# Scores as one product of 128 columns, and six of eight spreads of v by DMA instead of TensorE

## The chip, the cores and the metric

One Trainium2 chip, all 8 cores. The program is the same on each core; a core works on 8 of the 64 sequences and talks to no other. The metric is the device time of the slowest core in microseconds. Times inside a profile are counted from the first instruction of the profiled execution on its slowest core, core 7.

## What is computed

Two layers on `x` (64 sequences of 64 tokens, 256 features), float32 throughout. Cut to what matters:

```python
# layer 0: cross attention, 32 query heads in 8 groups of key/value heads, head size 8
q = x @ Wq + bq;  k = ctx @ Wk + bk;  v = ctx @ Wv + bv
scores = einsum('bkgld,bksd->bkgls', q, k) / sqrt(8) + mask
out = einsum('bkgls,bksd->bkgld', softmax(scores), v)
x = layernorm(out @ Wo + bo + x) * gamma + beta

# layer 1: time mixing with a recurrent state of 8 x 8 for each of 32 heads
xn = layernorm(x);  sx = shift(xn) - xn
mixes = xn + sx * (maa + tanh((xn + sx*maa_x) @ w1) @ w2)        # five of them
w = exp(-exp(td + tanh(mix1 @ dw1) @ dw2))
r, k, v = mix3 @ Wr.T, mix0 @ Wk.T, mix2 @ Wv.T;  g = silu(mix4 @ Wg.T)
for t in range(64):                       # per head
    a = k_t[:, None] * v_t[None, :]
    out_t = r_t @ (u * a + s)
    s = a + w_t[:, None] * s
x = x + (groupnorm(out) * g) @ Wo.T
# and channel mixing
xn2 = layernorm(x);  sx2 = shift(xn2) - xn2
x = x + sigmoid((xn2 + sx2*mr) @ fr.T) * (square(relu((xn2 + sx2*mk) @ fk.T)) @ fv.T)
```

## The kernel before, in words

A core has two groups, `i` = 0 and 1, of 4 sequences (256 tokens, `TOK`; `CM` = 512 is two halves of 128 features by 256 tokens). Each group owns four of the eight PSUM banks. Every step is a small function that waits on semaphores and issues its instructions, and each of the five engines has a list of such calls, written out by hand: the engine goes through its list strictly in order, so the lists set what can run beside what. Group 1 runs some 20 to 30 us behind group 0, so that one engine's work on one group lies beside another's work on the other. In a call, the first number is the group; a second one is a sequence `b`, a half `m` of the tokens, a pair `d` of value columns or one of the five mixes.

*Scores.* `qk(i, b, gp)` makes 128 rows by 512 scores in one bank with two products of 64 stationary columns, one for each half of the bank's partitions; `softmax` on VectorE (L629, L633), `expo` on ScalarE (L865), transposes `tr` (L344), their copies `pt_ev` (L871), `pv`, the reciprocal of the sums `rcpf`, and `o_ev` follow. Then `wo`, `residual0`, layer norm 0 (`spread0`, `ugf` L669, `x0f` L675), layer norm 1 (`spread1`, `normal1`), the transposes `tr1` and `xn1f`, `shift1` (L692), `w1mm`, its tanh (`xxxe`, `xxxp`, `xxxf`), and the five mixes by `w2mm`.

*The recurrence.* `v1mm`, `k1mm` and `r1mm` are products of three mixes, and `v1f` (L984), `k1f` (L1002) and `r1f` (L1006) copy them from PSUM to SBUF. A head has 8 value columns. For column j, every partition of a head needs the same row of v: `vrep(i, d)` spreads two columns, 2d and 2d+1, over the partitions by two products with selecting matrices (`sel0`, `sel1`) into banks 2 and 3 of the group. `outer(i, d)` (L741) multiplies k into it, and `scan(i, d)` (L750) runs the recurrence over time for both columns. As the two banks hold only one pair, `vrep(i, d+1)` waits for `outer(i, d)`. GpSimd multiplies by r (`receivep`, L1162; the last pair of group 1 on VectorE, `receive`, L755), `acc` sums over a head on TensorE, `rk1f` (L1155), `rukmm` and `bonusf` (L735) add the bonus term, and `gmm`, `ge`, `gatep` (L1150), `gatef`, `ggate` make the gate. Then `squareg`, `varg`, `rsqrtg`, `xhgf`, `gate` (L768), `wo1`, `res2` (L772), layer norm 2 and channel mixing.

*Transfers.* SP's queue loads inputs and weights in the first third and stores four pieces at the end; nothing moves between.

Calls of TensorE and VectorE around the recurrence of group 0, as they stand in the lists:

```python
dec1(0); v1mm(0); k1mm(0); r1mm(0); tr1(1, 0); tr1(1, 1)
dec2(0); vrep(0, 0); w1mm(1); vrep(0, 1); gmm(0); w2mm(1, 0); w2mm(1, 1); vrep(0, 2); w2mm(1, 2)

normal1(1, 1); outer(0, 0); scan(0, 0); xxgp(1); xxxp(1); outer(0, 1); shift1(1); mixes(1, 0)
mixes(1, 1); outer(0, 2); ggate(0); mixes(1, 2); scan(0, 1); decp(1); outer(0, 3); scan(0, 2)
```

## Time and profile before

| | |
|---|---|
| time, median of 3 runs | 128.05 us (127.84 to 128.27) |
| the profiled execution's own time | 128.11 us |
| its span on the slowest core | 126.3 us (cores 125.7 to 126.3) |
| busy: TensorE, VectorE, ScalarE, GpSimd | 114.0, 95.7, 77.8, 58.9 us |
| granted TensorE clock | 2.4 GHz, all slices at full |
| DMA | 6.73 MB, 6.17 of it on SP's queue, nearly all in the first fifth of the span |

The time of a run is longer than the span by what lies around the first and the last instruction, 1.8 us. Busy times are sums over the whole span, in which stages with different limits follow each other; a matmul counts as busy while it is in the pipeline, so a busy TensorE is not one at its peak. The chain that ended last is on TensorE for 44% of the span, on VectorE for 33%, on DMA for 6% and on ScalarE for 5%.

### The profile page before, as it was taken

The page shows a single profiled execution, that of the slowest core. Times are in us where ns is not written, and L with a number is a line of the kernel's source. Part 1 is how long each engine was busy: PE and PEld are TensorE (multiplying, and loading weights), DVE is VectorE, ACT ScalarE, POOL GpSimd, SP SyncE. Part 2 cuts the span into 40 slices and gives each one's busy share as a digit, 9 for nine tenths or more (in the row PEclk, how much of TensorE's full clock was granted, in tenths as well). Part 3 has the DMA queues.
Part 4 walks back from the last instruction along what each step waited for, and adds up shares of the span by engine and source line. Part 5 has one row for each costly group of instructions (what it writes and reads, how often), then busy time and mean ns, then how long its engine had stood idle before and what let it go on. Part 6 is the DMA issues. An engine that isn't in the chain of part 4 may idle for free.

```text
span 126.3 us, 2491 instructions; the slowest of 8 cores (125.7 to 126.3 us)
## 1 busy us (share of the span) xinstructions
PE 114.0 (90%) x906; PEld 73.5 (58%) x906; DVE 95.7 (76%) x188; ACT 77.8 (62%) x198; POOL 58.9 (47%) x66
## 2 busy tenths in 40 slices
PE   6938999999999999989989987898999896999990
PEld 5635454535748657667856665484643542777870
DVE  0033687998859985298945999999999998899652
ACT  0407487939567697994874569675036804768980
POOL 8005853960000000049639698999999940000051
PEclk9999999999999999999999999999999999999999
DMA  1899898700000000000000000000000000000013
GB/s 55 216 269 271 192 299 310 303 8 5 0 3 3 5 0 5 0 0 5 0 0 0 3 0 0 5 0 0 0 0 3 0 3 5 0 0 0 0 42 125
DMA packets 3484, 6.73 MB, mean 53 GB/s; under 512 B 1040, under 2 KB 1936, under 8 KB 3216
## 3 DMA queue, kind: packets, MB, share of 16 engines
q1 hardware_dynamic: 2880, 6.17, 16.0%
q10 hardware_dynamic: 592, 0.41, 1.4%
q8 instruction: 7, 0.11, 0.4%
q14 instruction: 5, 0.04, 0.1%
...
## 4 chain that ended last, share of the span: by engine, by line
PE 44%; DVE 33%; issue 9%; DMA 6%; ACT 5%; SPq 1%; DVEq 0%
PE bank L279 38%; DVE wide L750 10%; DMA w_sb<-w 6%; DVE wide L741 5%; PE bank L344 5%; DVE stat L652 4%; DVE mid L669 2%; DVE mid L680 2%; DVE x L675 2%; DVE mid L646 1%; DVE mid L692 1%; DVE mid L772 1%; DVE stat L654 1%; DVE mid L786 1%; ACT wide L871 1%
## 5 line engine op out<-in xcount | busy, mean ns | idle before, releaser
L279 PE MATMUL bank<-mid,w_sb 128*128 128x256 f32 (+3 forms) x160 | 28.0, 357 | 2.7 <-issue 0.8
L279 PEld LDWEIGHTS bank<-mid,w_sb 128*128 128x128 f32 (+2 forms) x160 | 21.5, 183 | 9.4 <-issue 3.9
L1180 POOL TENSOR_TENSOR mid<-mid,xn 128x512 f32<-128x512 f32 x8 | 9.8, 1224 | 28.7 <-DVE mid L718 28.4
L750 DVE TENSOR_TENSOR_SCAN wide<-bank,wide 128x512 f32<-128x512 f32 x16 | 18.6, 1207 | 0.3
L279 PE MATMUL bank<-w_sb,mid 128*128 128x256 f32 x64 | 16.2, 388 | 0.9 <-DVE wide L741 0.6
L1162 POOL TENSOR_TENSOR wide<-small,wide 128x1024 f32<-128x1024 f32 x7 | 16.4, 2358 | 1.1 <-DVE wide L750 1.1
L279 PE MATMUL bank<-wide 128*64 128x512 f32 x64 | 16.0, 609 | 0.4 <-issue 0.4
L279 PEld LDWEIGHTS bank<-w_sb,mid 128*128 128x128 f32 x64 | 11.4, 190 | 4.8 <-issue 2.5
L629 DVE TENSOR_REDUCE mx<-bank 128x8 f32<-128x512 f32 x16 | 11.0, 686 | 3.3 <-PE bank L279 3.1
L633 DVE TENSOR_TENSOR wide<-bank,mx 128x512 f32<-128x512 f32 x16 | 11.1, 692 | 1.1
L865 ACT ACTIVATE wide<-wide 128x512 f32<-128x512 f32 x16 | 9.6, 628 | 3.5 <-DVE wide L633 3.4
L871 ACT COPY wide<-bank 128x512 f32<-128x512 f32 x16 | 9.3, 582 | 3.6 <-PE bank L344 3.5
L741 DVE TENSOR_TENSOR wide<-small,bank 128x1008 f32<-128x1008 f32 x8 | 9.5, 1192 | 2.6 <-PE bank L279 2.5
L1145 POOL TENSOR_TENSOR mid<-mid 128x256 f32<-128x256 f32 x3 | 2.2, 726 | 19.0 <-DVE mid L799 18.9
L279 PE MATMUL bank<-small,cst 32*128 32x512 f32 x32 | 9.9, 636 | 0.3 <-DVE wide L741 0.3
L344 PE MATMUL bank<-cst,wide 128*128 128x128 f32 x64 | 10.1, 283 | 0.0
L1074 POOL TENSOR_TENSOR wide<-small,cst 128x512 f32<-128x512 f32 x6 | 6.6, 1117 | 7.6 <-DMA cst<-consts 7.6
L344 PEld LDWEIGHTS bank<-cst,wide 128*128 128x128 f32 x64 | 6.9, 141 | 5.0 <-issue 3.7
L279 PE MATMUL bank<-wide,cst 128*32 128x128 f32 (+1 forms) x160 | 9.0, 338 | 0.1
L886 ACT ACTIVATE stat<-stat,eps 128x1 f32<-128x1 f32 x12 | 3.5, 295 | 8.5 <-DVE stat L654 8.5
L279 PE MATMUL bank<-small,w_sb 128*128 128x256 f32 (+1 forms) x24 | 6.0, 390 | 2.1 <-DMA w_sb<-w 2.1
L279 PEld LDWEIGHTS bank<-wide 128*64 128x64 f32 x64 | 3.6, 135 | 6.0 <-issue 4.2
...
## 6 DMA issues: line engine op xcount, KB each, us to landing
...
out<-mid SPq DMA_DIRECT2D x4, 128.0 KB, 1.8
...
```

The costliest lines, as they stand in the source:

```text
L279: return nc.tensor.matmul(out, lhsT, rhs, start=start, stop=stop, skip_group_check=True)
L344: last = nc.tensor.transpose(T[i]["bank"][2][:, p * P:(p + 1) * P], T[i]["prob"][b % 2][:, at:at + P], C["ident"])
L629: v.tensor_reduce(m, sc, AXX, ALU.max).then_inc(S["mx"], 1)
L633: v.tensor_tensor(t["prob"][b % 2][:, gp * GROUP:(gp + 1) * GROUP].rearrange("p (k s) -> p k s", k=KV), sc, m.unsqueeze(2).broadcast_to([P ...
L652: v.bn_stats(stats(T[i], k, m), tile(src, m)).then_inc(S[done], 1)
L741: v.tensor_tensor(columns(T[i]["a"], d)[:, :, :, 1:L], for_both_columns(T[i]["k1"])[:, :, :, 0:L - 1], columns(T[i]["vrep"][:, :], 0)[:, : ...
L750: v.tensor_tensor_scan(column(T[i]["a"], j), T[i]["bank"][0][:, :], column(T[i]["a"], j), 0.0, ALU.mult, ALU.add).then_inc(S["s"], 1)
L865: s.activation(probs, probs, ACT.Exp).then_inc(S["exp"], 1)
L871: s.copy(T[i]["probT"][b % 2][:, gp * GROUP:(gp + 1) * GROUP], T[i]["bank"][2][:, :]).then_inc(S["pt_ev"], 1)
L1074: g.tensor_tensor(T[i]["kbd"][:, b * GROUP:(b + 1) * GROUP].rearrange("p (k s) -> p k s", k=KV), T[i]["kT"][:, b * L:(b + 1) * L].unsqueez ...
L1162: g.tensor_tensor(a, for_both_columns(T[i]["r1"]), a, ALU.mult).then_inc(S["rsp"], 1)
L1180: g.tensor_tensor(seqs(T[i]["mix"][n]), seqs(T[i]["mix"][n]), now(T[i]["xn1"][:, :]), ALU.add)\
```

## The change

Four things. (1) The queries are laid out so that the 128 rows of one score bank are neighbours, and `qk` is one product of 128 stationary columns. (2) TensorE spreads only columns 0 and 1 of v (`vrep(i)`, now into banks 1 and 2). For columns 2 to 7, SP sends v's 16 rows of a column to a DRAM tensor, each row eight times (`send_v`), and brings two columns at a time back to all 128 partitions, into a new SBUF tile `vr` (`fetch_v`). (3) `outer(i, d)` for d > 0 waits for the fetch and reads k from bank 3, where `k1mm` left it, and v from `vr`; `gmm` and `r1mm`, which write banks 1 and 2, wait for the first outer product. (4) The lists of all engines are in a new order. The diff, cut to its core:

```diff
+SPREAD = HS - 2
-CONST = ["ident", "sum8", "mean8", "center8", "sel0", "sel1"]
+CONST = ["ident", "sum8", "mean8", "center8", "sel0"]
...
+        spread_v = nc.dram_tensor("spread_v", (GROUPS, P, SPREAD, CM), F32).ap()
...
-                         [("a", HS * CM), ("e", 2 * NB * (L + 1))])
+                         [("a", HS * CM), ("e", 2 * NB * (L + 1)), ("vr", SPREAD * CM)])
...
+        def queries(t, gp):
+            return t["q2"][0:64, 2 * gp * TOK:2 * (gp + 1) * TOK].rearrange("p (b h t) -> p b h t", b=NB, h=2)
...
+            def send_v(i, j):
+                row = 32 * (j % 4) + HEADS * (j // 4)
+                sp.wait_ge(S["v1"], i + 1)
+                sp.dma_start(spread_v[i].rearrange("(h r) j n -> h r j n", r=HS)[:, :, j - 2, :],
+                             T[i]["v1"][row:row + HEADS, :].unsqueeze(1).broadcast_to([HEADS, HS, CM]))\
+                    .then_inc(VW[i][j // 2], 16)
+            def fetch_v(i, d):
+                sp.wait_ge(VW[i][d], 32)
+                sp.dma_start(T[i]["vr"][:, 2 * (d - 1) * CM:2 * d * CM].rearrange("p (j n) -> p j n", j=2),
+                             spread_v[i][:, 2 * (d - 1):2 * d, :]).then_inc(VR[i][d], 16)
...
+            for i in range(GROUPS):
+                send_v(i, 2); send_v(i, 3); send_v(i, 4); send_v(i, 5); fetch_v(i, 1)
+                send_v(i, 6); send_v(i, 7); fetch_v(i, 2); fetch_v(i, 3)
             store(0, 0); store(0, 1); store(1, 0); store(1, 1)
...
-                for h in range(2):
-                    n = ((2 * gp + h) * NB + b) * L
-                    last = mm(t["bank"][gp][64 * h:64 * h + 64, :], t["q2"][:, n:n + L],
-                              t["kbd"][:, b * GROUP:(b + 1) * GROUP])
-                last.then_inc(S["qk_mm"], 1)
+                n = (gp * NB + b) * P
+                mm(t["bank"][gp][:, :], t["q2"][:, n:n + P], t["kbd"][:, b * GROUP:(b + 1) * GROUP])\
+                    .then_inc(S["qk_mm"], 1)
...
-            def vrep(i, d):
-                if d == 0:
-                    pe.wait_ge(S["v1"], i + 1)
-                    pe.wait_ge(S["k1"], i + 1)
-                    pe.wait_ge(S["r1"], i + 1)
-                else:
-                    pe.wait_ge(S["a"], PAIRS * i + d)
-                for h in range(2):
-                    j = 2 * d + h
-                    rows = slice(32 * (j % 4), 32 * (j % 4) + 32)
-                    last = mm(T[i]["vrep"][:, h * CM:(h + 1) * CM], C["sel0" if j < 4 else "sel1"][rows, :],
-                              T[i]["v1"][rows, :])
+            def vrep(i):
+                pe.wait_ge(S["v1"], i + 1)
+                pe.wait_ge(S["mixb"], 4 * (i + 1))
+                for j in range(2):
+                    rows = slice(32 * j, 32 * j + 32)
+                    last = mm(T[i]["vrep"][:, j * CM:(j + 1) * CM], C["sel0"][rows, :], T[i]["v1"][rows, :])
                 last.then_inc(S["vrep_mm"], 1)
...
             def r1mm(i):
-                pe.wait_ge(S["v1"], i + 1)
+                pe.wait_ge(S["a"], PAIRS * i + 1)
             def gmm(i):
+                pe.wait_ge(S["a"], PAIRS * i + 1)
...
             def outer(i, d):
                 dve.wait_ge(S["k1"], i + 1)
-                dve.wait_ge(S["vrep_mm"], PAIRS * i + d + 1)
-                v.tensor_tensor(columns(T[i]["a"], d)[:, :, :, 1:L], for_both_columns(T[i]["k1"])[:, :, :, 0:L - 1],
-                                columns(T[i]["vrep"][:, :], 0)[:, :, :, 0:L - 1], ALU.mult).then_inc(S["a"], 1)
+                if d == 0:
+                    dve.wait_ge(S["vrep_mm"], i + 1)
+                    k, v_spread = T[i]["k1"], columns(T[i]["vrep"][:, :], 0)
+                else:
+                    dve.wait_ge(VR[i][d], 16)
+                    k, v_spread = T[i]["bank"][3][:, :], columns(T[i]["vr"], d - 1)
+                v.tensor_tensor(columns(T[i]["a"], d)[:, :, :, 1:L], for_both_columns(k)[:, :, :, 0:L - 1],
+                                v_spread[:, :, :, 0:L - 1], ALU.mult).then_inc(S["a"], 1)
...
-            normal1(1, 1); outer(0, 0); scan(0, 0); xxgp(1); xxxp(1); outer(0, 1); shift1(1); mixes(1, 0)
+            normal1(1, 1); shift1(1); outer(0, 0); xxxp(1); scan(0, 0); outer(0, 1); mixes(1, 0); xxgp(1)
```

What moves in the lists, at the three places that matter below. First SP's queue after the last weights, in the changed kernel (`small0` and `small1` hold v, `wide0` and `wide1` hold `vr`; the number behind an x counts like neighbours):

```order
L254 DMA w1_sb<-w1 128x3072
L263 DMA spread_v<-small0 128x1x512 x4
L269 DMA wide0<-spread_v 128x1024
L263 DMA spread_v<-small0 128x1x512 x2
L269 DMA wide0<-spread_v 128x1024 x2
L263 DMA spread_v<-small1 128x1x512 x4
L269 DMA wide1<-spread_v 128x1024
L263 DMA spread_v<-small1 128x1x512 x2
L269 DMA wide1<-spread_v 128x1024 x2
L277 DMA out<-mid0 128x256 x2
```

Before, the stores to `out` followed the weights directly; now twelve sends and six fetches stand between, and group 1's sends stand behind group 0's last fetch.

Second VectorE from `normal1` of group 1 (L680) to the third outer product, before (L741 outer, L750 scan, L692 `shift1`, L698 the step of the tanhs, L718 mixes, L730 `ggate`):

```order
L680 TENSOR_SCALAR mid1<-x0_1,stat1 128x256 x2
L741 TENSOR_TENSOR wide0<-small0,bank2 128x16x63
L750 SCALAR_TENSOR_TENSOR wide0<-bank0,wide0 128x512 x2
L698 TENSOR_SCALAR mid1<-mid1 128x64
L698 TENSOR_SCALAR mid1<-mid1 128x256
L741 TENSOR_TENSOR wide0<-small0,bank2 128x16x63
L692 TENSOR_TENSOR mid1<-xn1_1 128x512
L718 SCALAR_TENSOR_TENSOR mid1<-bank5,vec_sb,mid1 128x256 x2
L718 SCALAR_TENSOR_TENSOR mid1<-bank6,vec_sb,mid1 128x256 x2
L741 TENSOR_TENSOR wide0<-small0,bank2 128x16x63
```

and in the changed kernel (L697, L763, L772, L709, L715 and L735 are the same steps):

```order
L697 TENSOR_SCALAR mid1<-x0_1,stat1 128x256 x2
L709 TENSOR_TENSOR mid1<-xn1_1 128x512
L763 TENSOR_TENSOR wide0<-small0,bank1 128x16x63
L715 TENSOR_SCALAR mid1<-mid1 128x256
L772 SCALAR_TENSOR_TENSOR wide0<-bank0,wide0 128x512 x2
L763 TENSOR_TENSOR wide0<-bank3,wide0 128x16x63
L735 SCALAR_TENSOR_TENSOR mid1<-bank5,vec_sb,mid1 128x256 x2
L715 TENSOR_SCALAR mid1<-mid1 128x64
L735 SCALAR_TENSOR_TENSOR mid1<-bank5,vec_sb,mid1 128x256 x2
L735 SCALAR_TENSOR_TENSOR mid1<-bank7,vec_sb,mid1 128x256 x2
L763 TENSOR_TENSOR wide0<-bank3,wide0 128x16x63
```

`shift1` of group 1 moved ahead of the first outer product, the step of its wide tanh ahead of the first scan, and the outer products from the second on read bank 3 and `wide0`, where they read `small0` and bank 2.

Third GpSimd from the memset of `e0f(0)` on, before (L1155 `rk1f`, L1162 `receivep`, L1150 `gatep`, L1168 and L1180 the adds of the mixes, L1087 `e0f`):

```order
L1087 MEMSET wide0 128x8
L1155 TENSOR_TENSOR small0<-small0 128x512
L1110 TENSOR_TENSOR wide0<-restr0,s0m0 128x64
L1178 TENSOR_TENSOR mid0<-mid0 128x512
L1180 TENSOR_TENSOR mid0<-mid0,xn1_0 128x512
...
L1162 TENSOR_TENSOR wide0<-small0,wide0 128x1024
L1087 MEMSET wide1 128x8
L1150 TENSOR_SCALAR small0<-small0 128x512
L1168 TENSOR_TENSOR mid1<-mid1,xn1_1 128x512
```

and in the changed kernel (L1108, L1201, L1199, L1171, L1189, L1176, L1183):

```order
L1108 MEMSET wide1 128x8
L1199 TENSOR_TENSOR mid0<-mid0 128x512
L1201 TENSOR_TENSOR mid0<-mid0,xn1_0 128x512
...
L1199 TENSOR_TENSOR mid0<-mid0 128x512
L1201 TENSOR_TENSOR mid0<-mid0,xn1_0 128x512
L1171 TENSOR_SCALAR small0<-small0 128x512
L1189 TENSOR_TENSOR mid1<-mid1,xn1_1 128x512
L1201 TENSOR_TENSOR mid1<-mid1,xn1_1 128x512 x2
L1176 TENSOR_TENSOR small0<-small0 128x512
L1183 TENSOR_TENSOR wide0<-small0,wide0 128x1024
```

`e0f` of group 1 (`wide1`) moved ahead of two mixes of group 0, and `rk1f(0)` and `receivep(0,0)` from ahead of `gatep(0)` to behind it and behind three adds of group 1.

## Rows read from the trace of the kernel before

**Rows 1.** Busy time of each engine by stretch: us, engines, clock, DMA share, GB/s

```profile
9.00:39.00 30.00, 29.56 (x280) 15.88 (x281) 22.42 (x37) 20.43 (x41) 12.52 (x18) 1.00 0.49 151
67.50:103.00 35.50, 32.95 (x192) 19.78 (x191) 34.71 (x40) 19.07 (x47) 32.88 (x26) 1.00 0.01 1
```

**Rows 2.** Timeline, 14 to 19 us, TensorE: start, us, engine, line, operation

```profile
14.36 1.99 PE L279 MATMUL bank<-small,w_sb 128*128 128x256 f32 x8
16.19 0.60 PE L344 MATMUL bank<-cst,wide 128*128 128x128 f32 x4
16.72 1.94 PE L279 MATMUL bank<-wide 128*64 128x512 f32 x8
18.49 1.10 PE L279 MATMUL bank<-w_sb,small 128*64 128x64 f32 x32
```

**Rows 3.** Timeline, TensorE: centring, group 1's `w1mm`, a call of `vrep`

```profile
40.35 1.05 PE L279 MATMUL bank<-cst,w_sb 128*128 128x128 f32 x8
...
67.30 1.13 PE L279 MATMUL bank<-xn,w_sb 128*128 128x256 f32 x4
...
69.81 1.13 PE L279 MATMUL bank<-small,cst 32*128 32x512 f32 x4
```

**Rows 4.** Timeline, 59 to 74 us, VectorE

```profile
59.57 1.45 DVE L669 SCALAR_TENSOR_TENSOR mid<-mid,stat,rowv_sb 128x256 f32<-128x256 f32 x1
...
62.21 0.47 DVE L669 SCALAR_TENSOR_TENSOR mid<-mid,stat,rowv_sb 128x256 f32<-128x256 f32 x1
...
67.49 1.20 DVE L741 TENSOR_TENSOR wide<-small,bank 128x1008 f32<-128x1008 f32 x1 [2.54 <-PE bank L279]
68.82 2.34 DVE L750 TENSOR_TENSOR_SCAN wide<-bank,wide 128x512 f32<-128x512 f32 x2
...
71.36 1.20 DVE L741 TENSOR_TENSOR wide<-small,bank 128x1008 f32<-128x1008 f32 x1
72.47 1.74 DVE L692 TENSOR_TENSOR mid<-xn 128x512 f32<-128x512 f32 x1
...
74.32 1.66 DVE L718 SCALAR_TENSOR_TENSOR mid<-bank,vec_sb,mid 128x256 f32<-128x256 f32 x4
```

**Rows 5.** Timeline, 59 to 103 us, GpSimd

```profile
59.56 1.17 POOL L1180 TENSOR_TENSOR mid<-mid,xn 128x512 f32<-128x512 f32 x1
...
65.12 1.27 POOL L1155 TENSOR_TENSOR small<-small 128x512 f32<-128x512 f32 x1 [3.20 <-ACT small L1006]
...
71.30 2.36 POOL L1162 TENSOR_TENSOR wide<-small,wide 128x1024 f32<-128x1024 f32 x1 [1.08 <-DVE wide L750]
...
97.70 4.68 POOL L1162 TENSOR_TENSOR wide<-small,wide 128x1024 f32<-128x1024 f32 x2
```

**Rows 6.** Timeline, ScalarE: v's copy, the exponential of group 1's wide tanh

```profile
61.35 0.59 ACT L984 COPY small<-bank 128x512 f32<-128x512 f32 x1
...
69.94 0.39 ACT L919 ACTIVATE mid<-bank 128x256 f32<-128x256 f32 x1 [2.06 <-PE bank L279]
```

**Rows 7.** Timeline, 99 to 105 us, VectorE

```profile
99.62 0.69 DVE L735 TENSOR_TENSOR bank<-bank,small 128x512 f32<-128x512 f32 x1
...
100.55 2.33 DVE L750 TENSOR_TENSOR_SCAN wide<-bank,wide 128x512 f32<-128x512 f32 x2
102.80 0.40 DVE L768 TENSOR_TENSOR mid<-mid 128x256 f32<-128x256 f32 x1
103.11 1.22 DVE L755 TENSOR_TENSOR wide<-small,wide 128x1024 f32<-128x1024 f32 x1
...
104.88 0.43 DVE L652 BATCH_NORM_STATS2 stat<-mid 128x6 f32<-128x256 f32 x1
```

**Rows 8.** SP issuing a load; busy by stretch in the load stage; DMA issues: KB, us to landing

```profile
2.11 0.43 SPq L231 DMA_DIRECT2D small<-cT  x1
...
20.10:22.00 1.90, 1.90 (x13) 0.51 (x12) 1.18 (x2) 1.74 (x4) 0.99 (x3) 1.00 0.96 341
...
out<-mid SPq DMA_DIRECT2D x4, 128.0 KB, 1.8
```

More of the change, by code:

```diff
@@ L587, in _ @@
[L587 to L591 removed]
+            warm(0, 5); k_proj(0); v_proj(0); q_proj(0); v_proj(1); k_proj(1); qk(0, 0, 0); qk(0, 0, 1)
@@ new lines, in _ @@
+            pv(1, 1); w1mm(0); tr(1, 3, 0); pv(1, 2); tr(1, 3, 1); w2mm(0, 0); w2mm(0, 1); w2mm(0, 2)
+            w2mm(0, 3); pv(1, 3); w2mm(0, 4); wo(1, 0); wo(1, 1); dec1(0); v1mm(0); k1mm(0); tr1(1, 0); vrep(0)
+            tr1(1, 1); dec2(0); w1mm(1); gmm(0); w2mm(1, 0); w2mm(1, 1); w2mm(1, 2); r1mm(0); w2mm(1, 3)
+            v1mm(1); w2mm(1, 4); dec1(1); k1mm(1); vrep(1); rukmm(0); dec2(1); gmm(1); r1mm(1); wob(0, 0)
+            acc(0, 0); acc(0, 1); wob(0, 1); varg(0, 0); varg(0, 1); rukmm(1); wo1(0, 0); wob(1, 0); wob(1, 1)
@@ L819, in _ @@
+            o_ev(0, 0); softmax(0, 3, 1); softmax(1, 0, 0); softmax(1, 0, 1); v_ev(1); o_ev(0, 1)
             softmax(1, 1, 0); softmax(1, 1, 1); o_ev(0, 2); softmax(1, 2, 0); o_ev(0, 3); softmax(1, 2, 1)
[L820 to L822 removed]
@@ L823, in _ @@
-            add_x0(0); o_ev(1, 3); mixes(0, 2); residual0(1, 0); spread0(1, 0); residual0(1, 1); spread0(1, 1)
-            decp(0); ugf(1, 0); x0f(1, 0); spread1(1, 0); ugf(1, 1); x0f(1, 1); spread1(1, 1); normal1(1, 0)
-            normal1(1, 1); outer(0, 0); scan(0, 0); xxgp(1); xxxp(1); outer(0, 1); shift1(1); mixes(1, 0)
-            mixes(1, 1); outer(0, 2); ggate(0); mixes(1, 2); scan(0, 1); decp(1); outer(0, 3); scan(0, 2)
-            scan(0, 3); outer(1, 0); bonusf(0); scan(1, 0); outer(1, 1); scan(1, 1); outer(1, 2); ggate(1)
@@ L828, in _ @@
-            scan(1, 2); outer(1, 3); bonusf(1); xhgf(0, 0); scan(1, 3); gate(0, 0); receive(1, 3); res2(0, 0)
+            residual0(0, 0); spread0(0, 0); ugf(0, 0); residual0(0, 1); x0f(0, 0); spread0(0, 1); ugf(0, 1)
+            spread1(0, 0); x0f(0, 1); spread1(0, 1); normal1(0, 0); normal1(0, 1); o_ev(1, 0); softmax(1, 3, 0)
+            softmax(1, 3, 1); shift1(0); o_ev(1, 1); xxgp(0); xxxp(0); o_ev(1, 2); mixes(0, 0); mixes(0, 1)
+            o_ev(1, 3); mixes(0, 2); add_x0(0); residual0(1, 0); spread0(1, 0); residual0(1, 1); spread0(1, 1)
@@ new lines, in _ @@
+            decp(0); ugf(1, 0); ugf(1, 1); x0f(1, 0); x0f(1, 1); spread1(1, 0); spread1(1, 1); normal1(1, 0)
+            normal1(1, 1); shift1(1); outer(0, 0); xxxp(1); scan(0, 0); outer(0, 1); mixes(1, 0); xxgp(1)
+            mixes(1, 1); mixes(1, 2); outer(0, 2); scan(0, 1); ggate(0); outer(0, 3); decp(1); scan(0, 2)
+            bonusf(0); outer(1, 0); scan(0, 3); scan(1, 0); outer(1, 1); outer(1, 2); scan(1, 1); scan(1, 2)
+            ggate(1); xhgf(0, 0); outer(1, 3); gate(0, 0); scan(1, 3); bonusf(1); res2(0, 0); receive(1, 3)
```

98 lines of the change are left out of this document (44 added, 54 removed).

## The prediction, made before the changed kernel ran

> **What bounds the kernel now.** I read the stretches table first [rows 1]. From 9 to 39 us TensorE is busy 29.56 of 30 us: the attention half runs at TensorE's pace. From 67.5 to 103 us VectorE is busy 34.71 of 35.5 us, and GpSimd (32.88) and TensorE (32.95) stand close behind; in the chain that ended last this stretch is the outer products and scans on VectorE. So there a product taken from TensorE shortens nothing by itself; only less waiting or less work on VectorE does, and GpSimd must keep up. From 103 us no engine is full; the chain alternates between VectorE, ScalarE and TensorE.
>
> **The change, part by part.** *Scores.* Two score calls, eight matmul records, take from 16.72 to 18.49 us, 0.89 each [rows 2]: the two 64-column products already run side by side. One product of 128 columns and 512 moving elements is bounded by the query projection, four products of 256 elements from 14.36 to 16.19 us [rows 2], so 0.46 per 256 and 0.92 per 512. That is the one end; for the other I allow 0.79, a tenth less than now, since each half streams the same 512 elements today. Sixteen calls save between -0.03 and 0.1 us each; I take 0.06, and 14 x 0.06 = 0.8 us ahead of the output projection. The centring of Wv's weights (1.05 us at 40.35, [rows 3]), which stood behind that projection, now stands in this stretch and eats it. First half: 0.
>
> *Spreads of v.* A call of `vrep` takes 1.13 us of TensorE (at 69.81, [rows 3]); six of eight go, 6.8 us. They lie in VectorE's stretch, so I count 0, and ask what VectorE does instead.
>
> *VectorE, were the DMA free.* (a) Group 1's first layer norm: its first `ugf` took 1.45 us, begun beside a GpSimd operation of 1.17, where the second took 0.47 [rows 4, 5]. In the new order GpSimd stands at `e0f(1)`, which waits for `x0` of group 1, until after it: -1.0. (b) VectorE then waited 2.54 us, to 67.49, for the first spread, which waited for v's, k's and r's copies [rows 4]. Now the spread needs only v's, and `shift1(1)` goes first. With `normal1` done at 64.95 - 1.0 = 63.95, there come a spread (1.13) and a transpose on TensorE and two `xn1f` on ScalarE, which allows `shift1(1)` at about 66.2 and the outer product at about 67.0, 0.5 earlier. (c) But `xxxp(1)` now stands ahead of the first scan and waits for `w1mm(1)`, 2.5 us of TensorE (67.30 to 69.81, [rows 3]) that I put at 66.3 to 68.75, and for an exponential of 0.39 [rows 6]. So the scan comes at 69.6 instead of 68.82, and `outer(0,1)` at 71.95 instead of 71.36: +0.6. (d) From there VectorE has the same list, less `shift1(1)` (72.47 to 74.32 with its collision, so 1.85, the next instruction following at once) and less the second `bonusf` (0.69), plus a gate of 0.40 and a small step of 0.2: -1.95. The last scan ends at 102.88 + 0.6 - 1.95 = 101.5 [rows 4, 7]. (e) Then come `bonusf` 0.69, `res2(0,0)` (which with its gaps fills the 0.55 us between 104.33 and 104.88) and `receive(1,3)` 1.22: the first statistics of layer norm 2 start at 103.9, not 104.88 [rows 7]. The tail keeps its length: -1.0 us.
>
> *GpSimd.* `rk1f(0)` (65.12) and `receivep(0,0)` (71.30) now stand behind `gatep(0)`, which waits for `ge(0)`, itself behind `gmm(0)`, which now waits for the first outer product. GpSimd stands idle until about 71.9, then has 31.7 us without a gap (old: 71.30 to 102.38 for nearly the same list, [rows 5]) and ends about 103.6. `acc(1,1)` needs that and `receive(1,3)`, at 103.9: covered by 0.3 us. If that cover goes, GpSimd's lateness is paid one for one.
>
> *k from its bank, and the waits of `gmm` and `r1mm` on the first outer product*: 0. The outer product still has one input in PSUM and one in SBUF, and bank 3 is next written by `wob`, which waited for all four outer products already.
>
> *The new transfers.* Columns 2 to 7 of each group now go SBUF to DRAM to SBUF: six sends of 256 KB, each reading 16 partitions eight times over, and three fetches of 512 KB. All sit in SP's queue, in the order 2, 3, 4, 5, fetch 1, 6, 7, fetch 2, fetch 3; group 1's sends stand behind group 0's last fetch, which waits for 6 and 7. Issuing costs 0.43 us each [rows 8]. A fetch covers all partitions, so 512 KB at 341 GB/s, 1.54 us; a store of 128 KB takes 1.8 us to land, of which 0.38 is data, so 1.4 us is fixed, half ahead and half behind [rows 8]. No row shows a DMA whose SBUF side is 16 partitions, so a send's data time s has two ends: 0.77 us (256 KB at 341 GB/s, if only the engines count) and 6.15 us (an eighth of that rate, if it goes with the partitions read). No row is near either; I take the middle on a ratio scale, 2.2 us.
>
> The walk at s = 2.2, the queue served in order: v's copy ends at 61.9 (61.94 before, [rows 6]), data from 62.7. Sends 2 to 5 are done at 71.5, fetch 1 is moved by 73.0 and has landed at 73.7. `outer(0,1)`, due at 71.95, waits 1.75 us, and the mixes of group 1 stand behind it. Sends 6 and 7 end at 77.4, fetch 2 lands at 79.6, where `outer(0,2)` would be due at 76.0 + 1.75: 1.9 us more. Fetch 3 has landed at 81.1, in time. Group 1's v, moved back by the first wait, is there at 79.6; its data starts at 80.4, sends 2 to 5 take to 89.2, fetch 1 to 90.7, 6 and 7 to 95.1, fetch 2 lands at 97.3. `outer(1,2)`, right behind `outer(1,1)` in the new order, is due at 91.0 + 3.65: 2.65 us more. Waits together 6.3 us, all on the engine that sets the end.
>
> **Sum.** Against the profiled execution's 128.11 us (span 126.3 and 1.8 around it; 0.06 above the median of the three runs): 128.1 + 0 - 1.0 + 6.3 = **133.4 us**.
>
> The Trainium skill, SBUF — State Buffer, section "Door 1: The DMA port swizzle", says that a transfer's rate goes with the SBUF ports that its partitions reach, and that 16 neighbouring partitions reach four of sixteen, with 104 GB/s measured. By that a send would take an estimated 2.5 us and the sum would be 137 us. No run here shows it yet.
>
> **Rivals.** *The engines alone set the rate* (s up to 1.35). Fetch 2 of group 1 lands at 79.1 + 6s + 3.8 and must be there by 91.0, so below s = 1.35 no outer product waits, and the time is 127.1, down to 126.2 if `shift1(1)` and GpSimd collide less than now. For it: in the load stage all sixteen engines together moved 341 GB/s, and a send too is cut into 128 rows of 2 KB. Against it: those loads spread over all partitions. This is the case on the other side, and s = 1.35 is the point from which it decides.
>
> *The source partitions limit harder* than the middle taken. Each 0.1 us of s adds 1.2 us, as twelve sends stand in one queue, so 138 is reached at s = 2.6; the far end, 6.15, would give some 180 us. Against it stands that no row shows any transfer slowed by the partitions it touches. The rule named above speaks for it.
>
> *GpSimd becomes the bound* (sends fast, but `rk1f(0)` and `receivep(0,0)` come too late): half a receive step of 2.36 [rows 5] beyond its cover takes back the 1.0 us; 127.8 to 128.5. *The change of the scores does nothing*: already in the sum at nearly 0; without the 0.8 us the first half is 0.2 to 1.1 longer, 128.0 in the fast case.
>
> **Numbers.** Waits on the DMA set the time: 0.60, of it 0.15 for 128.5 to 132, 0.33 for 132 to 138, 0.12 beyond. Fast sends: 0.40, of it 0.32 for clearly faster (126.2 to 127.7) and 0.08 for GpSimd or the scores taking it back. The likeliest case's own range is 131 to 138; as the fast case holds a third, the range reaches to it: 126.2 to 138.0. 0.3% (0.4 us) is about what a measurement of this kernel can tell from no change: faster 0.32, within 0.08, slower 0.60.
>
> **What would show it.** Of the profile of the changed kernel: the landing times of the spread's DMAs (2.2 us of data each means about 10 us for four sends; 0.8 means 5); idle time of VectorE ahead of `outer(0,1)`, `outer(0,2)` and `outer(1,2)`, ended by a DMA into `wide` (1.75, 1.9, 2.65 us); the score product at 0.79 to 0.92 us; `ugf` of group 1 at 0.47; the first outer product at about 67 us; GpSimd idle ahead of `gatep(0)`. The forecast is wrong if all outer products start without a wait on a DMA: then the time is near 127, and if it is not, GpSimd's list or the start of the first scan was misread.

## The result and the profile after

The changed kernel takes **138.74 us** (median of 4 executions, 138.24 to 142.55) against 128.12 us for the kernel before on the same chip: a ratio of 1.082, 95% interval 1.078 to 1.087. It is slower, as forecast (133.4), but by 10.6 us where 5.3 were expected, and just outside the range, which ended at 138.0. The ratios compare only executions in which neither half of the chip was slowed as a whole. The profiled one has a span of 136.4 us, 10.1 more than before.

The waits show the expected mechanism at once. Below, the waits of VectorE and the two longest of TensorE in the changed kernel (us in total, times, longest):

```profile
DVE wide L763 <- DMA wide<-spread_v: 10.5, 4, 4.1
```

```profile
PE bank L304 <- DVE small L747: 5.8, 1, 5.8
PE bank L304 <- DVE mid L735: 4.1, 1, 4.1
```

L763 is the outer product: it waits four times for a fetch of spread v. TensorE, which before never waited over 1.0 us in this half, now stands still because VectorE is late: 5.8 us until group 1's gate (`ggate`, L747) is done and 4.1 us until the mixes (L735) are; both stand in VectorE's list behind a waiting outer product. VectorE's timeline shows where the four waits are, in brackets with what ended them:

```profile
55.26 0.42 DVE L663 TENSOR_TENSOR mid<-bank,xb 128x256 f32<-128x256 f32 x1
...
57.38 0.88 DVE L686 SCALAR_TENSOR_TENSOR mid<-mid,stat,rowv_sb 128x256 f32<-128x256 f32 x2
...
64.16 1.20 DVE L763 TENSOR_TENSOR wide<-small,bank 128x1008 f32<-128x1008 f32 x1
...
66.85 2.33 DVE L772 TENSOR_TENSOR_SCAN wide<-bank,wide 128x512 f32<-128x512 f32 x2
73.27 1.21 DVE L763 TENSOR_TENSOR wide<-bank,wide 128x1008 f32<-128x1008 f32 x1 [4.08 <-DMA wide<-spread_v]
...
78.61 1.21 DVE L763 TENSOR_TENSOR wide<-bank,wide 128x1008 f32<-128x1008 f32 x1 [1.69 <-DMA wide<-spread_v]
...
94.10 1.21 DVE L763 TENSOR_TENSOR wide<-bank,wide 128x1008 f32<-128x1008 f32 x1 [0.80 <-DMA wide<-spread_v]
...
99.23 1.21 DVE L763 TENSOR_TENSOR wide<-bank,wide 128x1008 f32<-128x1008 f32 x1 [3.93 <-DMA wide<-spread_v]
...
111.91 0.42 DVE L669 BATCH_NORM_STATS2 stat<-mid 128x6 f32<-128x256 f32 x1
```

Three things are to be seen. Group 1's first residual stands at 55.26 us, where it stood at 57.44 before, and the first scan at 66.85 instead of 68.82 [rows 4]: the front part became shorter by 2.0 to 2.2 us. `outer(0,1)` could have started right after the scan, at 69.2, and started at 73.27. And layer norm 2's first statistics stand at 111.91 instead of 104.88 [rows 7], 7.0 us later: 10.5 us of waits less 3.5 us gained.

From there to the end of the span it took 24.5 us (136.4 - 111.91), where it took 21.4 before (126.3 - 104.88). The other 3.1 us lie there, and they are not on every core. Span and mean granted clock of two cores, and stretches of the same two (us, busy time and instructions of PE, PEld, DVE, ACT, POOL, then granted clock, DMA share, GB/s), core 0 first:

```profile
core 0: 133.8 us, clock 0.949
...
core 7: 136.4 us, clock 0.912
```

```profile
95.00:100.00 5.00, 2.99 (x16) 1.62 (x16) 1.15 (x2) 1.89 (x6) 4.94 (x3) 1.00 0.78 195
100.00:105.00 5.00, 0.00 (x0) 0.00 (x0) 5.00 (x5) 0.84 (x3) 2.04 (x1) 0.80 0.12 46
105.00:110.00 5.00, 4.10 (x9) 2.88 (x10) 5.00 (x7) 1.81 (x4) 2.61 (x2) 0.52 0.01 2
115.00:125.00 10.00, 9.51 (x56) 7.72 (x55) 9.67 (x33) 8.09 (x25) 0.00 (x0) 1.00 0.01 2
```

```profile
90.00:95.00 5.00, 4.81 (x25) 2.95 (x23) 4.21 (x4) 3.08 (x6) 5.00 (x3) 0.92 0.91 197
95.00:100.00 5.00, 3.58 (x16) 1.86 (x16) 1.07 (x2) 1.40 (x5) 4.66 (x3) 0.81 0.74 184
100.00:105.00 5.00, 0.00 (x0) 0.00 (x0) 5.00 (x6) 1.06 (x3) 2.23 (x1) 0.72 0.14 57
105.00:110.00 5.00, 4.29 (x9) 3.02 (x10) 5.00 (x7) 1.81 (x4) 2.42 (x2) 0.50 0.01 2
115.00:125.00 10.00, 9.96 (x45) 8.23 (x46) 9.42 (x30) 7.22 (x23) 0.00 (x0) 0.81 0.00 0
```

On both cores TensorE does nothing at all from 100 to 105 us, and its clock stands at about half, the lower level of 1.2 GHz, when it starts again. Core 0 is back at 1.00 by 115 us and ends at 133.8 (its own tail is 21.7 us; those of cores 0 to 5 are 21.6 to 22.6). Cores 6 and 7 go from there to 0.81 and stay at it to the end; their tails are 24.7 and 24.5 us, and they set the time. But they had been at 0.81 before: the row from 95 to 100 us reads 0.81 on core 7 and 1.00 on core 0, and the row ahead of it 0.92, which is 0.81 for some 2 of its 5 us, so that the fall lies near 93 us. TensorE's wait of 5.8 us began at 99.8. So the wait came before the half level, but it did not start the 0.81. Before the change, this column read 1.00 in the whole of this half [rows 1].

The transfers themselves, as SP's queue issues them (start, us to issue, what):

```profile
59.77 5.77 SPq L263 DMA_DIRECT2D spread_v<-small  x4
67.13 0.58 SPq L269 DMA_DIRECT2D wide<-spread_v  x1
67.75 2.92 SPq L263 DMA_DIRECT2D spread_v<-small  x2
71.15 5.77 SPq L269 DMA_DIRECT2D wide<-spread_v  x2
```

The first fetch is issued when the first two sends have landed. So 67.13 - 59.77 = 7.36 us is a direct measure of two sends, and the experiments use it. v's copy ended at 59.75 and `outer(0,1)` got its data at 73.2, 13.45 us later; the prediction's walk gave 11.8 us for this at 2.2 us a send, so the same walk gives (13.45 - 11.8) / 4 more for each of four sends: 2.6 us.

### The profile page after: what moved, and what is told of

Its sections match the earlier page's. It is cut to its first block, busy times and chain, and to the rows that moved or that the text cites. A ratio compares the mean times of both kernels' runs of the same rounds, so it can differ in the third digit from the quotient of the medians.

```text
span 136.4 us, 2397 instructions; the slowest of 8 cores (133.7 to 136.4 us)
## 1 busy us (share of the span) xinstructions
PE 115.0 (84%) x850; PEld 79.2 (58%) x850; DVE 95.9 (70%) x188; ACT 78.7 (58%) x198; POOL 58.5 (43%) x66
## 4 chain that ended last, share of the span: by engine, by line
PE 41%; DMA 25%; DVE 14%; ACT 7%; issue 7%; SPq 3%; DVEq 0%
PE bank L304 36%; DMA spread_v<-small 11%; DMA wide<-spread_v 10%; DMA w_sb<-w 5%; PE bank L367 4%; SPq L263 3%; DVE mid L735 2%; DVE wide L772 2%; DVE stat L669 2%; ACT wide L892 1%; DVE wide L625 1%; ACT mid L961 1%; DVE mid L663 1%; DVE mx L646 1%; ACT wide L886 1%
## 5 line engine op out<-in xcount | busy, mean ns | idle before, releaser
L304 PE MATMUL bank<-mid,w_sb 128*128 128x256 f32 (+3 forms) x160 | 30.1, 375 | 7.3 <-DVE mid L735 4.1
L304 PEld LDWEIGHTS bank<-mid,w_sb 128*128 128x128 f32 (+2 forms) x160 | 23.1, 197 | 13.5 <-issue 8.6
L304 PE MATMUL bank<-w_sb,mid 128*128 128x256 f32 x64 | 19.5, 458 | 0.1
L772 DVE TENSOR_TENSOR_SCAN wide<-bank,wide 128x512 f32<-128x512 f32 x16 | 18.4, 1201 | 0.0
L1183 POOL TENSOR_TENSOR wide<-small,wide 128x1024 f32<-128x1024 f32 x7 | 16.4, 2354 | 3.1 <-DVE wide L772 3.1
L304 PEld LDWEIGHTS bank<-w_sb,mid 128*128 128x128 f32 x64 | 14.3, 232 | 4.4 <-issue 1.0
L304 PE MATMUL bank<-wide 128*128 128x512 f32 x32 | 16.2, 610 | 0.0
L1201 POOL TENSOR_TENSOR mid<-mid,xn 128x512 f32<-128x512 f32 x8 | 10.2, 1285 | 11.5 <-DVE mid L735 11.2
L763 DVE TENSOR_TENSOR wide<-bank,wide 128x1008 f32<-128x1008 f32 x6 | 7.2, 1205 | 10.5 <-DMA wide<-spread_v 10.5
L650 DVE TENSOR_TENSOR wide<-bank,mx 128x512 f32<-128x512 f32 x16 | 11.1, 692 | 1.1
L304 PE MATMUL bank<-wide,cst 128*32 128x128 f32 (+1 forms) x160 | 9.8, 359 | 1.5 <-POOL wide L1183 1.5
L304 PE MATMUL bank<-small,s8u 128*128 128x256 f32 x8 | 3.2, 536 | 5.8 <-DVE small L747 5.8
L304 PEld LDWEIGHTS bank<-wide 128*128 128x128 f32 x32 | 5.1, 189 | 3.1 <-issue 2.2
L1108 POOL MEMSET wide<- 128x8 f32 x2 | 0.2, 111 | 15.4 <-DVE x L692 15.4
## 6 DMA issues: line engine op xcount, KB each, us to landing
xb<-xtok SPq DMA_DIRECT2D x2, 256.0 KB, 10.1
```

The lines of the kernel that those rows point to most:

```text
L304: return nc.tensor.matmul(out, lhsT, rhs, start=start, stop=stop, skip_group_check=True)
L650: v.tensor_tensor(t["prob"][b % 2][:, gp * GROUP:(gp + 1) * GROUP].rearrange("p (k s) -> p k s", k=KV), sc, m.unsqueeze(2).broadcast_to([P ...
L763: v.tensor_tensor(columns(T[i]["a"], d)[:, :, :, 1:L], for_both_columns(k)[:, :, :, 0:L - 1], v_spread[:, :, :, 0:L - 1], ALU.mult).then_i ...
L772: v.tensor_tensor_scan(column(T[i]["a"], j), T[i]["bank"][0][:, :], column(T[i]["a"], j), 0.0, ALU.mult, ALU.add).then_inc(S["s"], 1)
L1183: g.tensor_tensor(a, for_both_columns(T[i]["r1"]), a, ALU.mult).then_inc(S["rsp"], 1)
L1201: g.tensor_tensor(seqs(T[i]["mix"][n]), seqs(T[i]["mix"][n]), now(T[i]["xn1"][:, :]), ALU.add)\
```

## The experiments

### What makes a send slow

Theory: it is where the 16 source rows lie in SBUF. Rivals: SP's issue, the pieces of 2 KB, the writes to DRAM. The first run moves the source rows apart and nothing else.

```diff
-                row = 32 * (j % 4) + HEADS * (j // 4)
-                             T[i]["v1"][row:row + HEADS, :].unsqueeze(1).broadcast_to([HEADS, HS, CM]))\
+                             T[i]["v1"][j % 8::8, :].unsqueeze(1).broadcast_to([HEADS, HS, CM]))\
```

> Each of the twelve sends reads its 16 rows of v eight partitions apart instead of from 16 neighbouring partitions; bytes, descriptors and order stay, and the outputs differ from the reference's, since other rows of v are spread. Theory 1 (where the 16 source rows lie sets the rate of a send; 2.6 us of data time each in the changed kernel): a send takes 1.5 us or less, the waits of VectorE for the spread v fall from 10.5 us to under 3, and the time from 138.7 to 125 to 129 us. Rival (the issue on SyncE's queue at 1.44 us a send, the 2 KB pieces, or the writes to DRAM set the rate): a send stays near 2.6 us, the waits near 10.5 us and the time at 138 to 139 us.

Measured: 128.46 us (one execution), 10.3 less than the changed kernel. SP's queue:

```profile
60.06 3.15 SPq L262 DMA_DIRECT2D spread_v<-small  x4
64.53 0.34 SPq L268 DMA_DIRECT2D wide<-spread_v  x1
```

Two sends take 4.47 us instead of 7.36, and VectorE waits for spread v once, 2.6 us, instead of 10.5. The same bytes in the same number of pieces, through the same queue to the same DRAM: the rivals are out. The issue on SP shrank along, from 1.44 to 0.79 us a send; that it does not set the rate is seen two runs further on, where SP had issued four sends after 5.02 us and the first two alone needed 11.97.

Two further runs ask whether it is the rows' nearness or a fixed set of paths. The first has rows two apart:

```diff
+                             T[i]["v1"][j:j + 32:2, :].unsqueeze(1).broadcast_to([HEADS, HS, CM]))\
```

> The sends read 16 rows of v two partitions apart, within 32 neighbouring partitions (outputs not the reference's, other rows are spread). From the first send's issue to the first fetch's issue, which waits for the first two sends, the changed kernel took 7.36 us (16 neighbouring rows) and the run with rows eight apart 4.47 us. Theory P (a fixed set of paths into SBUF, each with its own rate, decides; 32 neighbouring partitions reach as many as rows eight apart do): 4.3 to 4.8 us, and a time of 127.5 to 129.5 us. Rival N (the nearness of the rows decides by degrees): 5.2 to 7 us, and 131 to 138 us.

The second takes four rows, 32 apart, 32 times each:

```diff
-                sp.dma_start(spread_v[i].rearrange("(h r) j n -> h r j n", r=HS)[:, :, j - 2, :],
+                sp.dma_start(spread_v[i].rearrange("(h r) j n -> h r j n", r=32)[:, :, j - 2, :],
+                             T[i]["v1"][j::32, :].unsqueeze(1).broadcast_to([4, 32, CM]))\
```

> Each send reads 4 rows of v, 32 partitions apart, 32 times each instead of 16 rows 8 times each; bytes and pieces stay (outputs not the reference's). Theory P (paths into SBUF; partitions 32 apart share one, so that these four rows reach half as many paths as 16 neighbouring rows): a send takes twice 2.6 us, 12 us from the first send's issue to the first fetch's, and a time of 160 to 172 us. Rival N (nearness decides): the rows are as far apart as they can be, 4.5 us or less and about 128 us. Rival R (each source row has its own rate, 99 GB/s over 16): a quarter of the rate, over 20 us to the first fetch and over 220 us. The port formula of the Trainium skill, SBUF — State Buffer, section Door 1: The DMA port swizzle, puts these four rows on two ports and 16 neighbouring rows on four; by it Theory P holds.

Measured: 127.24 and 163.54 us (one execution each). SP's queue in the run with rows two apart, then in the one with rows 32 apart:

```profile
59.08 3.38 SPq L262 DMA_DIRECT2D spread_v<-small  x4
63.61 0.34 SPq L268 DMA_DIRECT2D wide<-spread_v  x1
```

```profile
59.58 5.02 SPq L262 DMA_DIRECT2D spread_v<-small  x4
71.55 0.33 SPq L268 DMA_DIRECT2D wide<-spread_v  x1
```

Two apart is as fast as eight apart (4.53 us), though the rows lie within 32 partitions. Thirty-two apart is the slowest of all: 11.97 us for two sends, and VectorE waits 38.1 us for spread v. Nearness falls, and so does a fixed rate for each row, which asked for over 20 us. Theory P holds in both, with the first run's time 0.3 us below its interval. The port rule of the Trainium skill (SBUF — State Buffer, section "Door 1: The DMA port swizzle") puts the four kernels' source rows on four, eight, eight and two ports; the measured 7.36, 4.47, 4.53 and 11.97 us are the shorter the more ports there are, so the traces agree with it.

The run with rows 32 apart differs in a second thing, and that is a rival which its expectation did not name. Below are stretches in which nearly all that moved was sends, the last two columns being the busy share of the 16 DMA engines and the GB/s: 16 neighbouring rows, rows eight apart, rows 32 apart, and, from the next run, v sent once from all 128 partitions.

```profile
62.00:64.00 2.00, 1.92 (x10) 1.25 (x9) 0.46 (x1) 1.32 (x5) 1.92 (x4) 1.00 0.92 101
```

```profile
62.00:64.00 2.00, 1.92 (x11) 0.98 (x8) 0.39 (x2) 1.32 (x5) 1.92 (x5) 1.00 0.93 192
```

```profile
62.00:64.00 2.00, 1.92 (x11) 1.40 (x10) 0.64 (x2) 1.42 (x4) 1.92 (x3) 1.00 0.24 51
```

```profile
60.00:62.00 2.00, 1.44 (x9) 0.82 (x9) 1.72 (x6) 1.82 (x7) 1.92 (x2) 1.00 0.33 129
```

A share of 0.92 is nearly all of the sixteen engines, 0.24 is four of them: the run with four rows had a quarter of the engines at work. The rows also say how long one engine was at one piece of 2 KB (share, times 16 engines, times 2048 bytes, divided by the rate): 0.30, 0.16, 0.154 and 0.084 us. Four engines at 0.084 us a piece would have moved the 256 pieces of two sends in 5.4 us; at 0.154 us they need 9.9, which with some 2 us around it makes the 11.97. So having four engines does not explain this run by itself: each piece took nearly twice as long as in the send from all partitions. Whether sixteen engines would be as slow on rows 32 apart, no run shows.

The remedy is then to send v once, from all 128 partitions, and to repeat rows where DRAM is read:

```diff
+                sp.dma_start(spread_v[i], T[i]["v1"]).then_inc(VW[i][1], 16)
...
+                for j in (2 * d, 2 * d + 1):
+                    row = 32 * (j % 4) + HEADS * (j // 4)
+                    sp.dma_start(column(T[i]["vr"], j - 2), spread_v[i][row:row + HEADS, :].unsqueeze(1).broadcast_to([HEADS, HS, CM])).then_inc(VR[i][d], 16)
```

> v goes to DRAM once for each group, 256 KB from all 128 partitions in one transfer, and is repeated eight times by the fetches, which read each row of 2 KB eight times from DRAM; six fetches of 256 KB for each group land the same 1.5 MB in SBUF. Theory 1 (the sends from 16 partitions are what is slow): the send takes 1.5 us of data time or less, fetches move over 180 GB/s, the first pair lands by 67 to 68 us, VectorE waits under 1.5 us for spread v, and the time is 124 to 127 us, faster than the kernel before. Rival (repeating rows is slow wherever it is done, or DRAM is): 512 KB of fetches take over 4 us, the waits stay above 5 us and the time above 132 us.

```profile
60.42 0.33 SPq L262 DMA_DIRECT2D spread_v<-small  x1
62.46 3.72 SPq L268 DMA_DIRECT2D wide<-spread_v  x6
```

The send, 256 KB as before, has landed 2.04 us after its issue, and no outer product waits for a DMA any more. Yet the time is only 128.30 us in the median of ten executions (126.56 to 131.5; the ratio of those compared is 0.994, 0.990 to 0.998), not 124 to 127. The transfers are settled, and something else costs time.

### What the removed products were good for

The next run leaves the transfers out altogether.

```diff
-                send_v(i, 2); send_v(i, 3); send_v(i, 4); send_v(i, 5); fetch_v(i, 1)
-                send_v(i, 6); send_v(i, 7); fetch_v(i, 2); fetch_v(i, 3)
...
-                    dve.wait_ge(VR[i][d], 16)
-                    k, v_spread = T[i]["bank"][3][:, :], columns(T[i]["vr"], d - 1)
+                    dve.wait_ge(S["v1"], i + 1)
+                    k, v_spread = T[i]["bank"][3][:, :], for_both_columns(T[i]["v1"])
```

> The twelve sends and six fetches are left out, and the outer products of columns 2 to 7 take v's own rows, unspread, so the outputs differ from the reference's; every instruction on the engines stays. This is the changed kernel with transfers that cost nothing. If the transfers are the whole loss: no wait for spread v, the layer-norm-2 statistics begin near 101 us, TensorE's stall of 5.8 us ahead of group 1's bonus product goes and its granted clock after 105 us stays above 0.9; 124 to 126 us. If GpSimd or the new order of the engines costs by itself: 127.5 us or more with no wait for a transfer. By the prediction's own sum (first half at zero) it would be 127.1 us.

Measured: **130.96 us** (130.3 to 131.8; ratio 1.025, 1.021 to 1.029). With transfers that cost nothing the kernel is slower than before. The cores of the profiled execution, then TensorE's waits on core 2, then stretches of core 2:

```profile
core 1: 124.7 us, clock 1.000
core 2: 129.1 us, clock 0.912
core 3: 126.1 us, clock 0.934
...
core 5: 122.7 us, clock 0.985
core 6: 123.2 us, clock 1.000
```

```profile
PE bank L303 <- POOL wide L1182: 3.2, 1, 3.2
PE bank L303 <- POOL mid L1200: 1.7, 1, 1.7
```

```profile
85.00:90.00 5.00, 3.52 (x20) 1.90 (x18) 5.00 (x6) 1.71 (x4) 5.00 (x4) 0.91 0.00 0
90.00:95.00 5.00, 3.31 (x12) 1.41 (x13) 4.39 (x6) 1.21 (x3) 5.00 (x3) 0.52 0.02 5
...
105.00:110.00 5.00, 4.91 (x28) 2.56 (x21) 3.07 (x10) 2.58 (x9) 0.00 (x0) 0.81 0.00 0
```

Of what was expected, only the second case comes near (127.5 us or more with no wait for a transfer), and it blamed GpSimd or the order as such. The spans sort by the clock: cores near 1.0 need 122.7 to 124.7 us, two cores 126.1 and 129.1. On core 2 the clock reads 0.91 in the mean from 85 to 90 us, which is a fall to 0.81 near 87.6; TensorE's wait of 3.2 us for GpSimd's receive step followed, from 88.5 to 91.7, then the half level, and in the end 0.81 again. Cores 1 and 6 had the same wait (3.3 us) and kept 1.00. So again the wait goes with the half level, and not with the start of the 0.81. In each of the five executions one core or more had a mean of 0.91 to 0.93, while on the same chip no core of the kernel before was under 0.994 in 19 executions. The kernel before had a spread of v on TensorE in such places (eight, 1.13 us each [rows 3]), and no wait over 1.0 us there. What was removed from TensorE is therefore a suspect, and the new order is another.

To test the first, idle products, whose results nobody reads, go into the two longest waits:

```diff
+            def fill(n):
+                for _ in range(n):
+                    mm(T[0]["bank"][2][:, :], C["ident"], W["fv"])
...
-            dec2(1); gmm(1); r1mm(1); wob(0, 0)
-            acc(0, 0); acc(0, 1); wob(0, 1)
+            dec2(1); gmm(1); fill(3); r1mm(1); wob(0, 0)
+            acc(0, 0); fill(6); acc(0, 1); wob(0, 1)
```

> The run without transfers (outer products of columns 2 to 7 from unspread v, outputs not the reference's) with nine idle products of 128 x 512 added on TensorE, whose results nobody reads: three ahead of group 1's receptance product and six between the two halves of group 0's column sums, where TensorE stood idle for 1.7 and 3.3 us and its granted clock fell afterwards to between 0.5 and 0.8 on two of eight cores. Theory A (the slow cores of that run, 126 to 129 us of span against 123 to 124.7, come from TensorE's idle time in the new order, by its clock): no stretch under 0.95 on any core, all spans 122.5 to 124.5 us, time 125 to 126 us instead of 130.96. Rival (the clock falls for a reason outside TensorE's own stalls, or the idle products only delay): one or more cores still at 126 us or more, time 127.5 us or more.

> The version in which v goes to DRAM once and the fetches repeat it, with the same nine idle products. Theory A: all cores at 123 to 124.5 us of span, granted clock at least 0.985, time 125.2 to 126.2 us against 128.3 of the kernel before, a ratio of 0.975 to 0.985, and less spread over the executions than 126.6 to 131.5 us. Rival: spread and median as without the idle products, 126.5 to 128.5 us.

Measured: 128.32 us (ratio 1.002) without transfers, 128.35 us (1.003, 1.002 to 1.005) with them. Half of theory A came true: all eight cores at 0.995 to 1.000 in both, and the executions of each within 0.7 us. But the spans of the profiled ones are 125.2 to 126.6 us, not 123. The timeline of the run without transfers says why, TensorE first, then VectorE:

```profile
91.24 5.42 PE L303 MATMUL bank<-w_sb,cst 128*128 128x512 f32 x12
96.59 1.07 PE L303 MATMUL bank<-wide,cst 128*32 128x512 f32 x8
```

```profile
98.42 0.43 DVE L787 TENSOR_TENSOR mid<-bank,small 128x256 f32<-128x256 f32 x1 [4.31 <-ACT mid L1039]
```

I had taken 0.6 us for an idle product, the mean of one record of that shape; each has two records and takes 0.9 us. Six of them filled 5.4 us where the wait was 3.3, and VectorE then waited 4.3 us for the normalisation behind them. The other three stood behind `gmm(1)`, which was the product that waited. So five, in the right places:

```diff
+            dec2(1); fill(2); gmm(1); r1mm(1); wob(0, 0)
+            acc(0, 0); fill(3); acc(0, 1); wob(0, 1)
```

> v goes to DRAM once and the fetches repeat it, with five idle products on TensorE instead of nine: two ahead of group 1's gate product, where it stood idle for 1.7 us, and three between the two halves of group 0's column sums, where it stood idle for 3.3 us. An idle product of 128 x 512 took 0.91 us in the runs with nine (six in 5.42 us), so that five take 4.5 us and end with the stalls. Theory A (TensorE's idle time alone lowers its clock; the nine delayed group 0's normalisation by 2.7 us beyond the stall): granted clock at least 0.985 on all cores, spans 123 to 124.7 us, time 125.3 to 126.3 us, 2 us under the kernel before. Rival 1 (too little work to hold the clock): some cores at 0.91 to 0.96 and 126.5 to 128.5 us as without idle products. Rival 2 (any idle product delays as much as it helps): clock at 1.0 and 127 to 128.3 us.

> The run without transfers (outer products of columns 2 to 7 from unspread v, outputs not the reference's) with the same five idle products. Theory A: no core under 0.985, spans 122.5 to 124.5 us, time 125 to 126 us instead of 130.96 without idle products and 128.32 with nine. Rival 1: cores at 126 to 129 us with a clock of 0.91 to 0.94, time 129 us or more. Rival 2: clock 1.0 and 127 us or more.

Measured: **126.42 us** (126.40 to 126.58) with v sent once, a ratio of 0.988 to the kernel before (0.986 to 0.990), and 126.26 us without transfers (0.987, 0.985 to 0.990). Both are up to 0.3 us above the interval expected, and rivals 1 and 2 are out: in the profiled executions no core is under 0.983, and the spans are 123.0 to 124.8. TensorE in the run with v sent once, core 0:

```profile
88.13 2.84 PE L302 MATMUL bank<-w_sb,cst 128*128 128x512 f32 x6
91.52 1.07 PE L302 MATMUL bank<-wide,cst 128*32 128x512 f32 x8 [0.54 <-POOL wide L1186]
```

The products end 0.54 us before the sums that they precede can start: they delay nothing. The run without transfers is 4.7 us shorter with them (130.96 to 126.26), and that is the two slow cores and no more: the six others had needed 122.7 to 124.7 us without idle products, and the eight need 123.1 to 124.4 with five. What the idle products are shown to do is to keep the half level away: with nine no core left 1.00 between 85 and 124 us. That they also keep the 0.81 away is not shown. The runs without them and the runs with them were on different chips; on the chip of the nine, the two runs that had none (rows two apart and 32 apart, one execution each) show only 1.00 and 0.50 in their traces; and one of the five executions of the run without transfers and with five idle products took 140.1 us, with cores 2 and 3 at a mean clock of 0.82.

With no core at 0.81, the transfers cost 0.2 us (126.42 against 126.26): sent once, they are covered. This version beats both kernels, the one before by 1.2%.

The same test on the changed kernel itself, nine idle products in its longest wait:

```diff
+                    mm(T[0]["bank"][0][:, :], C["ident"], W["fv"])
...
-            varg(0, 1); rukmm(1)
+            varg(0, 1); fill(9); rukmm(1)
```

> The changed kernel with nine idle products of 128 x 512 ahead of group 1's bonus product, in TensorE's stall of 5.8 us that ended at 105.64 us. VectorE's waits for spread v should stay at 10 to 11 us, since the sends are as they were. If the loss of clock after that stall (0.50 at 105 to 110 us, 0.81 from 115 us to the end) is what makes the tail 3.1 us longer than in the kernel before, the tail from the first layer-norm-2 statistics to the end is 21.4 to 22 us instead of 24.5 and the time 135 to 136 us. If the tail is long for another reason (order, GpSimd): 138 to 139 us, with the granted clock high all the same.

Measured: 136.40 us (136.0 to 136.5), 2.3 less than the changed kernel, a ratio of 1.065 (1.063 to 1.068) to the kernel before. Layer norm 2's statistics and the stretch before the end, core 5:

```profile
112.74 0.41 DVE L674 BATCH_NORM_STATS2 stat<-mid 128x6 f32<-128x256 f32 x1
...
115.00:125.00 10.00, 9.43 (x53) 7.59 (x52) 9.50 (x32) 8.14 (x24) 0.00 (x0) 1.00 0.01 2
```

The tail is 134.2 - 112.74 = 21.5 us, as before the change, and from 85 to 125 us the clock reads 1.00 on every core. The nine took 7.9 us and so outlasted the stall, which puts the statistics 0.8 us later and leaves 2.3 of the 3.1 us as gain. The longer tail is the clock's doing, as the tails of the changed kernel's own cores say (21.6 to 22.6 us at 1.00, 24.5 and 24.7 at 0.81). The idle products took the half level away on all eight cores. The missing 0.81 cannot be credited to them: in the changed kernel it began near 93 us, and in this run it was already missing there, ahead of the first idle product at 99.75 us.

### Where the front part's 2 us came from

One run makes the score products alone, in the kernel before:

> The kernel before with one edit: each score product takes 128 stationary columns at once instead of two products of 64 columns, and the evictions of q write the layout that it needs; order and all else stay. By the prediction's terms: 0.8 us at most off TensorE's work in the first half and nothing on the path, 127.8 to 128.4 us, with group 1's first residual at 57.0 to 57.5 us. If the products themselves are what shortened the first half by 2.2 to 2.5 us (new order only following): group 1's first residual near 55.5 us and 126 to 127 us. If the order is what did it: as by the prediction, 127.8 to 128.4.

```diff
-                for h in range(2):
-                    n = ((2 * gp + h) * NB + b) * L
-                    last = mm(t["bank"][gp][64 * h:64 * h + 64, :], t["q2"][:, n:n + L],
-                              t["kbd"][:, b * GROUP:(b + 1) * GROUP])
-                last.then_inc(S["qk_mm"], 1)
+                n = (gp * NB + b) * P
+                mm(t["bank"][gp][:, :], t["q2"][:, n:n + P], t["kbd"][:, b * GROUP:(b + 1) * GROUP])\
+                    .then_inc(S["qk_mm"], 1)
```

The other run adds the new order of all engines up to group 0's key product:

> The kernel before with the scores as one product of 128 columns, and the new order of all engines up to group 0's key product and group 1's layer-norm-0 statistics; from there on the old order, with v spread on TensorE as before. The prediction put the first half at zero: 127.8 to 128.4 us. By the profile of the changed kernel the first half is 2.2 us shorter (group 1's first residual at 55.27 instead of 57.44 us): if all of it lies on the path of the old second half as well, 125.6 to 126.3 us; if the second half takes some back by waits, in between.

Measured: 127.13 us for the products alone (ratio 0.993, 0.991 to 0.995), 127.37 us with the order (0.993, 0.990 to 0.997). The cores start their first score product up to 1.8 us apart, as their loads land, so that the distance from it is the better measure. On core 7 with the products alone:

```profile
12.55 2.07 PE L283 MATMUL bank<-wide 128*128 128x512 f32 x4 [0.76 <-ACT wide L860]
...
16.63 1.88 PE L283 MATMUL bank<-wide 128*128 128x512 f32 x4
...
38.25 0.41 DVE L648 TENSOR_TENSOR mid<-bank,xb 128x256 f32<-128x256 f32 x1
```

From there to group 0's first residual: 25.70 us, and 26.75 before (from 12.41 to 39.16): 1.05 us saved, though a pair of calls takes 1.88 us against 1.94 [rows 2]. From that residual to group 1's the products alone leave 18.28 us as it was, and the new order makes it 17.30: another 1.0 us. Together that is 2 us; the rest of the 2.2 is that core 7 began 0.3 us earlier in the changed kernel's execution (12.07 against 12.41). The order's part did not reach the end of the kernel in this run. Four of its ten executions were at 127.8 to 128.6 us, each with a core or two at 0.99 of full clock, but the others, at 126.9 to 127.6, are no faster than the products alone either; where it is given back was not tested.

## Why the prediction was wrong

- **Direction, the waits and their cause: right.** Four waits of VectorE for the spread v, in front of three outer products that the walk named and one that it did not (`outer(1,1)`, 0.80 us).
- **The price of a send: the term that was too low.** "No row is near either; I take the middle on a ratio scale, 2.2 us." Measured 2.6. At 1.2 us for each tenth that is 4.8 us, 11.1 us of waits instead of 6.3; 10.5 came. The rival that the source partitions limit harder described what happened: at s = 2.6 it gave 138. That this is so near the measured time is luck in part, as the next items and the tail lie outside it. The Trainium skill's 104 GB/s for 16 neighbouring partitions (SBUF — State Buffer, section "Door 1: The DMA port swizzle"), which the prediction left out of its sum, gave an estimated 2.5 us and 137; the trace agrees with the page, with 101 GB/s from 62 to 64 us.
- **"First half: 0": wrong by 2.2 us, in the kernel's favour.** The products' term was about right (0.8 taken, 1.05 measured). The centring's 1.05 us did not show, and the new order saved another 1.0 between the two residuals.
- **VectorE without the DMA: right, apart from the front part.** `ugf` of group 1 took 0.88 us for two, where 0.47 each had been said. The first outer product (64.16) and scan (66.85) came 2.8 us earlier than written, of which the front part is 2.2.
- **GpSimd: right in kind.** It stood idle ahead of its gate step (3.69 us) and was not the bound.
- **"The tail keeps its length": wrong by 3.1 us on the slowest core.** It took 24.5 us instead of 21.4, with a granted clock of 0.81 there; cores that were back at 1.00 took 21.6 to 22.6. The sum had no term for the clock. For the six spreads taken from TensorE the prediction said "They lie in VectorE's stretch, so I count 0", and they may be the reason: TensorE waits in their places, and the clock fell in all executions of the run without transfers and in none of the kernel before. But the order changed too, and the 0.81 began ahead of the long waits, so what lowers the clock stays open. For the rival of fast sends it matters more: 127.1 us was said for it, and 130.96 came, though the six cores that were not at 0.81 needed spans of 122.7 to 124.7 us, less than the 125.3 that the 127.1 stands for.

Put together from the prediction's own terms: 128.1 - 1.0 - 2.2 + 10.5 + 3.1 = 138.5 us, with 138.74 measured. Against the forecast, 4.2 us more waits and 3.1 us of clock stand against 2.2 us gained in front: two of the three misses nearly cancelled, by luck.
